# Outputs of a true state at the end of the tile that formed it, and VectorE's order in the tile to match

### What is the reference?

```python
h = take(W.T, x)
# recurrence, on n = layernorm(h)
u = gelu(n @ W_u.T + b_u) * sigmoid(n @ W_g.T + b_g)
s[t] = s[t-1] @ A.T + u[t] @ Bm
y[t] = s[t] @ Cm.T + D
h = h + y
# feed-forward, on n = layernorm(h); the weights are integers times 1/127
h = h + (silu(n @ w_gate.T) * (n @ w_up.T)) @ w_down.T
```

### What does the change do?

TensorE takes `state_outputs(j + 1)` no longer behind `gate_up(j, 0)`, but one tile earlier, between `down` 2 and `down` 3 of the tile in which the state is formed; the same holds for the last state's odd rows. VectorE adds the rows and takes their statistics ahead of `hid_mul(j, 0)` instead of behind it. In tile 0, `norm_apply` and `to_blocks` move from behind `hid_mul(0, 1)` and `hid_lo(0, 0)` to ahead of them, as in the other tiles.

```diff
                     gate_up(j, 0)
                     if j == 0:
                         true_outputs(2, EVEN, xt_ps[:, 0, :])
-                    elif j + 1 < LAST:
-                        pe.wait_ge(plo_set, j + 2)
-                        state_outputs(j + 1)
-                    elif j < LAST:
-                        pe.wait_ge(plo_set, j + 2)
-                        true_outputs(LAST, ODD, xt_ps[:, 0, :])
-                    if j > 0:
+                    else:
                         down(j - 1, KH - 2)
                     gate_up(j, 1)
...
                     gate_up(j, 5)
                     down(j, 1)
                     down(j, 2)
+                    if j + 2 < LAST:
+                        pe.wait_ge(plo_set, j + 3)
+                        state_outputs(j + 2)
+                    elif j + 2 == LAST:
+                        pe.wait_ge(plo_set, TILES)
+                        true_outputs(LAST, ODD, xt_ps[:, 0, :])
                     down(j, 3)
...
             for j in range(TILES):
-                hid_mul(j, 0)
                 if j == 0:
                     true_rows(1, ODD, y_bank)
-                    true_rows(2, EVEN, xt_ps[:, 0, :])
                 elif j + 1 < LAST:
                     true_add(j + 1, ODD, xt_ps[:, :, 0:DIM])
                     true_stats(j + 1, ODD)
                     true_add(j + 2, EVEN, xt_ps[:, :, DIM:])
                     true_stats(j + 2, EVEN)
                 elif j < LAST:
                     true_rows(LAST, ODD, xt_ps[:, 0, :])
-                if 0 < j < LAST:
+                hid_mul(j, 0)
+                if j == 0:
+                    true_rows(2, EVEN, xt_ps[:, 0, :])
+                if j < LAST:
                     norm_apply(TILES + j + 1)
                     to_blocks(TILES + j + 1)
                 for m in range(1, KH - 1):
                     hid_mul(j, m)
                     hid_lo(j, m - 1)
-                    if m == 1 and j == 0:
-                        norm_apply(TILES + 1)
-                        to_blocks(TILES + 1)
```

### What did one profiled run look like?

One profiled execution on the slowest core, in us unless ns is written; L12 is line 12 of the kernel. 1 busy time (PEld: TensorE's weight loads), 2 busy tenths in 40 slices (PEclk: granted clock), 3 DMA queues, 4 the chain that ended last, 5 costly groups with the idle time before them and its releaser, 6 DMA issues.

```text
span 575.7 us, 9089 instructions
## 1 busy us (share of the span) xinstructions
PE 565.9 (98%) x3390; PEld 501.8 (87%) x3390; DVE 425.2 (74%) x893; ACT 249.9 (43%) x432; POOL 160.2 (28%) x200
## 2 busy tenths in 40 slices
PE   9999999999999999999999999999999999999997
PEld 7888899899899899887888888888888888888786
DVE  3877677777677634877788798798788788779865
ACT  4655555555354432143443452453353353344343
POOL 6778877766762600000000000000000000000000
PEclk9999999999999999998999999999999999999999
DMA  6262211222210001130431341341242243133122
GB/s 194 83 223 90 83 56 56 69 70 65 75 55 20 20 19 55 38 92 1 129 110 35 113 123 43 93 129 39 90 128 58 73 128 92 39 109 110 38 73 76
DMA packets 27086, 45.88 MB, mean 80 GB/s; under 512 B 4000, under 2 KB 14368, under 8 KB 27040
## 3 DMA queue, kind: packets, MB, share of 16 engines
q1 hardware_dynamic: 22608, 36.09, 20.9%
q0 software_dynamic: 3072, 8.39, 4.9%
q10 hardware_dynamic: 1360, 0.79, 0.5%
HBM read 24.81 MB, written 20.45 MB: 79 GB/s over the span
## 4 chain that ended last, share of the span: by engine, by line
PE 90%; DVE 4%; DMA 2%; ACT 1%; issue 1%; POOL 0%; SPq 0%; POOLq 0%; DVEq 0%; ACTq 0%
PE up_ps L602 29%; PE up_ps L440 15%; PE st_ps L630 14%; PE st_ps L458 8%; PE xt_ps L582 6%; PE st_ps L403 3%; PE st_ps L469 3%; PE xt_ps L469 3%; PE xt_ps L394 3%; PE st_ps L411 2%; DMA raw<-b_n 1%; PE up_ps L547 1%; PE up_ps L411 1%; DVE xn L902 1%; DMA raw<-x_dram 1%
## 5 line engine op out<-in xcount | busy, mean ns | idle before, releaser
L602 PE MATMUL up_ps<-xT,w_ff 128*128 128x512 f32 x768 | 191.1, 395 | 3.2 <-DVE xT L919 2.0
L602 PEld LDWEIGHTS up_ps<-xT,w_ff 128*128 128x128 f32 x768 | 138.7, 188 | 30.4 <-issue 2.2
L832 ACT ACTIVATE work<-up_ps 128x512 f32<-128x512 f32 x96 | 57.1, 595 | 156.5 <-PE up_ps L602 156.5
L630 PEld LDWEIGHTS st_ps<-w_ff,hT 128*128 128x128 f32 x752 | 97.7, 188 | 5.2
L334 POOL TENSOR_SCALAR var_eps<-mv 128x4 f32<-128x4 f32 x32 | 7.5, 234 | 340.0 <-DVE mv L873 339.8
L630 PE MATMUL st_ps<-w_ff,hT 128*128 128x256 f32 x752 | 99.0, 281 | 0.0
L1079 DVE TENSOR_TENSOR work<-up_ps,work 128x512 f32<-128x512 f32 x96 | 65.4, 681 | 33.8 <-ACT work L832 33.7
L440 PE MATMUL up_ps<-xT,w 128*128 128x512 f32 x336 | 84.2, 399 | 0.0
L440 PEld LDWEIGHTS up_ps<-xT,w 128*128 128x128 f32 x336 | 61.3, 188 | 12.8
L326 POOL DMA_INDIRECT hres<-table,idx x64 | 66.2, 1034 | 19.4 <-issue 17.4
L1072 DVE TENSOR_TENSOR hT<-work,hT 128x512 fp32r<-128x512 f32 x96 | 65.5, 683 | 2.2 <-ACT hT L839 0.6
(11 more groups left out here) (101 smaller groups left out, 650.8 us busy)
## 6 DMA issues: line engine op xcount, KB each, us to landing
x_dram<-raw SPq DMA_DIRECT2D x60, 128.0 KB, 2.3
raw<-x_dram SPq DMA_DIRECT2D x15, 512.0 KB, 4.0
out<-hres SPq DMA_DIRECT2D x15, 512.0 KB, 4.9
bv_dram<-bv SPq DMA_DIRECT2D x16, 256.0 KB, 2.0
s_in<-bv_dram SPq DMA_DIRECT2D x16, 256.0 KB, 2.7
hres<-table,idx POOLq DMA_INDIRECT x64, 2.8
hres<-w_gate SPq DMA_DIRECT2D x1, 768.0 KB, 4.6
hres<-w_up SPq DMA_DIRECT2D x1, 768.0 KB, 7.0
```

The lines of the kernel that those rows point to most:

```text
L602: mm = pe.matmul(up_ps[:, 2 * (m % 2) + side, :], w_gu[:, ws, k, c:c + P], xT[:, rs, k, :], start=n == 0, stop=n == KD * len(parts) - 1)
L630: mm = pe.matmul(dn_ps[:, r // 2, r % 2, :], hT[:, m % H_SLOTS, hs, c:c + P], w_dn[:, ws, m, :], start=m == 0 and r % 2 == 0 and n == 0, s ...
L832: act.activation(silu[:, m % 2, :], up_ps[:, 2 * (m % 2), :], ACT.Silu, scale=SCALE).then_inc(silu_set, 1)
```

### How long did it take before?

| | |
|---|---|
| median of 3 runs | 576.28 us (576.23 to 576.77) |
| the profiled execution's own time | 578.36 us |
| its span | 575.7 us |
| TensorE busy | 565.9 us, 98% |
| TensorE weight loads (overlap the products) | 501.8 us, 87% |
| VectorE busy | 425.2 us, 74% |
| ScalarE busy | 249.9 us, 43% |
| GpSimd busy | 160.2 us, 28% |
| mean granted TensorE clock | 0.996 |

### What happened to the run time?

Run time stayed within half a per cent, down by 0.43%.

| | before | after |
|---|---|---|
| median | 576.28 us (575.90 to 577.28, 5 runs) | 573.80 us (573.30 to 574.99, 5 runs) |
| ratio, 95% interval | | 0.9957 (0.9945 to 0.9969) |
| the profiled execution's own time | 578.36 us | 574.01 us |
| its span | 575.7 us | 570.8 us |
| its mean granted TensorE clock | 0.996 | 1.000 |

The change saves 2.5 us (1.8 to 3.2 us by the interval): 0.43%. The two profiled executions differ by more: 4.4 us in time and 4.9 us in span.

What follows compares the result with a forecast made beforehand. The prediction took TensorE to bound phase 2, with gains only where it waits. Its terms, -3.8 (tile 1), -1.2 (tile 14), +0.6 (tile 0) and +0.3 us (column changes), summed to -4.1 us: 572.2 us, range 571.0 to 573.8 us.

Steps and rivals of the forecast that it cites:

- TensorE bounds phase 2: In undisturbed tiles of phase 2 TensorE runs product after product, so moving work inside such a tile saves nothing.
- The wait of tile 1: Start of tile 1: TensorE's wait for rows through DRAM goes, with its slow products; 2.03 + 0.92 + 0.85 = 3.8 us saved.
- The slow products: Gate and output products behind tile 1's wait, at lowered granted clock: 0.92 and 0.85 us extra, gone with the wait.
- The wait of 1.2 us in tile 14: Tile 14, fourth pair: its 1.19 us wait for VectorE goes, as VectorE has its rows before the tile begins.
- a new wait of 0.6 us: Tile 0: the second hid_mul ends at about 248.7 to 249.0 us, so the fourth pair waits about 0.6 us.
- Further changes between product widths: More changes between 512 and 256 columns cost, as an estimate, 0.3 us in all.
- The rival: Moved products lose their 1.0 us margin; 14 tiles wait 0.4 us each, about 577.8 us; slower by over 0.2%: chance 0.03.

### Why was the prediction right in direction and too large?

The change takes away two waits of TensorE, and that is the whole gain. With the part in tiles 0 and 1 alone the kernel was 1.2 us faster (0.6 to 1.7 us); with the part in tiles 13 and 14 alone it was 1.1 us faster (0.6 to 1.6 us). Together that is 2.3 us, and the whole change measured 2.5 us (576.28 to 573.80 us; ratio 0.9957, 0.9945 to 0.9969), which is the same within these intervals. The spans agree: 573.5 us at the median before, 572.4 us and 572.0 us with either part, 570.8 us with both; 1.1 + 1.5 = 2.6 us beside 2.7 us. The forecast was a gain of 4.1 us, to 572.2 us, and the measured median lies at the slow end of its range (571.0 to 573.8 us). Point by point:

- **TensorE bounds phase 2 and moved work saves nothing inside an undisturbed tile: right.** A tile takes 20.93 us before (408.28 to 429.21 us) and 20.94 us after (260.85 to 281.79 us).
- **The wait of tile 1 costs 3.8 us, of which 2.03 us waiting and 1.8 us slow products: this term was wrong.** That the wait goes was right: after the change output products stand in its place, and the rows come earlier. By the trace after, either would do: VectorE has the first half of the rows ready at about 256.8 us, where TensorE without the moved products would come to them at 258.07 us; and the moved products take 2.8 us, more than any wait seen here. Neither was run without the other, so which of them is needed is not shown. Its price was read from one recorded execution that was unlike most. A third trace of the kernel before has a wait of 0.99 us, followed by gate products of 2.17 us and output products of 2.89 us at full clock, and there the stretch from the down products ahead of the wait to those behind the output products takes 8.73 us, 1.3 us more than in an undisturbed tile (7.43 us); its span is 573.6 us, against 575.7 us of the recorded one, and 573.5 us is the median of 33 executions. Measured alone, this part of the change gave 1.2 us (1.1 us of span) after its own cost of 0.4 us in tile 0. So the wait is worth about 1.3 to 1.6 us, not 3.8 us. This term alone is 2.2 to 2.5 us too large, more than the whole error of 1.6 us; the terms below erred the other way, by 0.3, 0.2 and 0.1 us.
- **The slow products belong to the wait: right as a mechanism, wrong as a cost of the ordinary execution.** Two traces with a wait of 2.03 us have 1.8 and 1.7 us of slow products behind it, and two with 0.99 and 1.53 us have none beyond 0.15 us. When the rows were made to reach DRAM later, the wait was 4.36 us, the clock was under 0.999 in all four executions, and the kernel took 5.4 us more. The granted clock of 262 to 268 us was 0.80 in the recorded execution, 1.00 in the third trace and 0.56 with the late rows. That is a mean of the two levels, 2.4 and 1.2 GHz, over the stretch: in half-microsecond stretches it is 1.00 or 0.50 but where it changes. The Trainium skill (TensorE: Matmul & The Clock Gate, What's actually happening) says that the gate in front of the array passes half or all of the pulses, depending on how busy the array has lately been; the traces agree in that products behind a long wait were slow and those behind a short one were not.
- **What sets the wait is the load of the rows from DRAM.** The same 512 KB landed after 4.2, 3.7 and 3.2 us, and the wait was 2.03, 1.53 and 0.99 us: nearly microsecond for microsecond. What stands ahead of the load did not differ: it was issued 3.7 us behind the transposes in all four traces. The Trainium skill (DMA: Bandwidth & Descriptors, Anatomy of one DMA) fits transfers issued by GpSimd with 2.0 us and a share of the bytes at 436 GB/s; as an estimate that is 3.2 us for 512 KB. The quickest load here, issued by SyncE, took just that, and the other two took longer.
- **The wait of 1.2 us in tile 14 goes: right.** The wait is gone from the trace, and this part alone gave 1.1 us of time and 1.5 us of span. In the trace the stretch from the third pair to the down products behind the fourth is 1.5 us shorter (5.17 to 3.65 us), 0.3 us more than the 1.19 us of the forecast, as a wait is longer counted from the start that was due and the products behind it took 0.1 us more.
- **Tile 0 gets a new wait of 0.6 us: right in kind, too large.** The second hid_mul ends at 248.59 us where 248.7 to 249.0 us was forecast, and TensorE's fourth pair starts 0.28 us late and takes 0.11 us longer: 0.4 us.
- **Further changes between product widths cost 0.3 us in all: too large.** No row stood behind this figure. At 0.01 us for a tile, by the two tile times above, it is about 0.2 us at most, and the two profiled executions differ by 0.15 us over the twelve tiles between the two waits.
- **The rival, a wait of the moved products for their state in each tile,** did not come: after the change no wait on the gate, up, down or output products of phase 2 is left but the late start of 0.28 us in tile 0.

With the measured sizes the sum is -1.3 to -1.6, -1.5, +0.4 and +0.2 us, which is -2.2 to -2.5 us, beside the measured -2.5 us. The recorded trace of before and that of after tell a true story about those two executions (3.5 us less up to the second pair of tile 1, 1.5 us less in tile 14, 0.15 us more between them, 4.9 us in all), but some 2 us of it were no property of the kernel at the median. The forecast had a warning at hand: the recorded execution took 578.36 us, where the three timed runs took 576.23 to 576.77 us, and its clock was 0.996. It used those 2 us as if every run paid them.

Left open: why the load from DRAM took 4.2 us in some executions and 3.2 us in others. It is not a slow execution as a whole: in each of these traces the 14 later loads of this kind landed after 3.3 to 4.7 us, mostly about 4.0 us, whatever the first did. Two of the three executions of the kernel before that were recorded with a full trace took over 578 us, and none of 56 others took over 577.6 us, so that recording has a part in the long load is not excluded; the recorded executions of the other kernels lay within 0.3 us of their medians in time. Open is also whether the wait in those executions of the kernel before that show a clock of 0.999 (12 of 33) was longer than in the rest. Filling the wait with products whose results nobody reads changed the time by -0.6 us (-1.2 to -0.1 us) and the span by +0.4 us, so it says only that there were no 1.5 us to be had from the clock in an ordinary execution.

### What carries over to other kernels?

Set the profiled execution's own time beside the timed median before pricing anything from its trace: where it is longer, as here by 2.1 us, look for that excess first, above all in a wait on a transfer with slow products behind it, and price the wait without it. A wait at the meeting of two stages that hangs on a load through DRAM can be covered, as here, by independent work of the same engine in its place and by rows that come earlier; it is then worth its ordinary length. That this also guards against the rare long wait is not shown: it was not tested, though of 16 executions without the wait none had a clock under 0.999. In this kernel, moving work within a tile in which the engine was busy without a gap did nothing (20.93 and 20.94 us), so count the gaps and leave the rest.

### What did the runs show of the hardware?

- The same 512 KB load landed after 3.2, 3.7 or 4.2 us in traces of kernels that are the same up to it, while the 14 later loads of each of these traces took about 4.0 us (3.3 to 4.7 us).
- The lowered clock need not begin in the wait. In the recorded execution of before it fell at about 261.0 us, 1.1 us after the products had begun again; in another recorded execution of the same kernel it fell 0.2 us after they had begun. With the rows made to reach DRAM later it fell about 2 us into the wait of 4.36 us.
- A single wait of 2.03 us on TensorE was followed by 1.7 to 1.8 us of extra product time; one of 4.36 us by 2.3 us; those of 0.99, 1.19 and 1.53 us by none beyond about 0.1 us on the first eight products (2.12 to 2.17 us instead of 2.02 us).
- Time less span was 1.8 us for the kernel with the unread products and 2.9 to 3.1 us for the others: against the kernel before it was 0.6 us faster in time and 0.4 us longer in span.
